# Feed-forward network of a transformer layer, moved from the projection pass into the attention steps

**Trace summary.** How to read it: one execution, slowest core, us unless ns; L and a number is a source line. 1 busy time by engine, 2 the same in 40 slices (tenths; PEclk the granted TensorE clock), 3 DMA queues, 4 the chain that set the end, 5 groups by cost and what they waited for, 6 DMA issues and landing times.

```text
span 3485.9 us, 71873 instructions
## 1 busy us (share of the span) xinstructions
PE 3330.9 (96%) x21187; PEld 1095.0 (31%) x21187; DVE 2938.9 (84%) x3381; ACT 2473.0 (71%) x4770; POOL 499.5 (14%) x425
## 2 busy tenths in 40 slices
PE   7999999979999999999999999999999999999996
PEld 3555555532222222222222222222222222222222
DVE  5555555569999999999999999999899999999992
ACT  2444444428888878787878787878787878888785
POOL 3444444420000000001010101010101000000001
PEclk9999999979999999999999999999999999999998
DMA  3222222232222222222222222231312122222211
GB/s 102 81 81 80 84 83 84 83 79 60 59 82 61 79 64 74 63 74 63 79 62 85 63 74 77 65 97 44 93 48 90 54 86 59 86 59 82 61 55 48
DMA packets 323470, 253.22 MB, mean 73 GB/s; under 512 B 126848, under 2 KB 283776, under 8 KB 323200
## 3 DMA queue, kind: packets, MB, share of 16 engines
q1 hardware_dynamic: 323200, 249.56, 24.3%
HBM read 155.06 MB, written 93.32 MB: 71 GB/s over the span
## 4 chain that ended last, share of the span: by engine, by line
PE 60%; issue 6%; DVE 5%; ACT 3%; DMA 1%; SPq 1%; ACTq 1%; POOL 0%; DVEq 0%; POOLq 0%
PE psum L907 25%; PE psum L895 20%; PE psum L123 10%; DVE minus_max L152 5%; PE psum L917 3%; ACT o_sum L978 2%; PE psum L130 1%; ACT probs L987 1%; DMA q_stack<-max_parts 0%; SPq L101 0%; ACTq L986 0%; DMA outputs<-o_sum 0%; SPq L112 0%; DMA inv_wide<-inverses 0%; SPq L103 0%
## 5 line engine op out<-in xcount | busy, mean ns | idle before, releaser
L987 ACT ACTIVATE probs<-psum 128x512 f32<-128x512 f32 x4096 | 2138.1, 606 | 521.7 <-PE psum L895 521.5
L152 DVE TENSOR_REDUCE minus_max<-psum 128x1 f32<-128x1024 f32 x2048 | 2395.9, 1217 | 109.5 <-PE psum L123 84.5
L895 PE MATMUL psum<-q_stack,k_stack 50*128 50x512 f16 x4096 | 1192.8, 383 | 64.6 <-ACT probs L987 25.8
L907 PE MATMUL psum<-probs,v_ones 128*32 128x512 f32 x8192 | 1094.1, 606 | 12.8 <-ACT o_sum L978 2.7
L123 PE MATMUL psum<-k_stack,q_stack 48*128 48x512 f16 x4096 | 984.2, 387 | 30.0 <-DVE minus_max L152 17.4
L895 PEld LDWEIGHTS psum<-q_stack,k_stack 50*128 50x128 f16 x4096 | 294.6, 94 | 1152.7 <-ACT probs L987 966.7
L1065 POOL TENSOR_TENSOR o_norm_t<-o_b,inv_wide 128x1024 f32<-128x1024 f32 x32 | 75.4, 2357 | 2170.4 <-DMA inv_wide<-inverses 2170.4
L123 PEld LDWEIGHTS psum<-k_stack,q_stack 48*128 48x128 f16 x4096 | 219.4, 93 | 406.0 <-DVE minus_max L152 305.9
L442 DVE SCALAR_TENSOR_TENSOR h_t<-psum,silu_gate 128x512 f32<-128x512 f32 x192 | 132.8, 692 | 224.4 <-ACT silu_gate L673 224.4
L564 PE MATMUL psum<-xn_high,w_half 128*128 128x512 f16 x768 | 292.5, 381 | 8.6 <-issue 8.6
L564 PE MATMUL psum<-xn_low,w_half 128*128 128x512 f16 x768 | 292.1, 380 | 0.0
(11 more groups left out here) (70 smaller groups left out, 1307.9 us busy)
## 6 DMA issues: line engine op xcount, KB each, us to landing
q_stack<-q_parts SPq DMA_DIRECT2D x768, 64.0 KB, 2.4
outputs<-o_sum SPq DMA_DIRECT2D x128, 256.0 KB, 2.2
x_t<-x SPq DMA_DIRECT2D x32, 512.0 KB, 4.4
q_parts<-parts SPq DMA_DIRECT2D x64, 256.0 KB, 2.1
gate_rows<-gate_t SPq DMA_DIRECT2D x32, 512.0 KB, 3.1
x_b<-x SPq DMA_DIRECT2D x16, 1024.0 KB, 8.7
gate_b<-gate_rows SPq DMA_DIRECT2D x16, 1024.0 KB, 10.8
o_b<-outputs SPq DMA_DIRECT2D x64, 256.0 KB
```

What stands on the lines that cost most here:

```text
L152: self.nc.vector.tensor_reduce(self.minus_max[:, half, unit:unit + 1], self.psum[:, bank:bank + 2].rearrange("p a n -> p (a n)"), AX.X, AL ...
L895: pe.matmul(psum[:, n % S_BANKS], maxima.k_stack[rows, g, kt * P:(kt + 1) * P], maxima.q_stack[rows, g, half, HEAD_AT[j]], start=True, sto ...
L907: ins = pe.matmul(psum[32 * j:32 * j + 32, O_BANK], maxima.v_ones[:, g, kt], probs[:, kt % NR, HEAD_AT[j]], start=(kt == 0), stop=(kt == K ...
L987: nc.scalar.activation(probs[:, kt % NR, j], psum[:, (PER_GROUP * s + j) % S_BANKS], ACT.Exp, scale=SCORE_SCALE).then_inc(exp_done, 1)
```

**Starting point.**

| | before |
|---|---|
| median of 3 runs | 3501.47 us (3491.15 to 3502.1) |
| profiled execution | 3487.81 us, span 3485.9 us |
| busy: TensorE (PE), VectorE (DVE), ScalarE (ACT), GpSimd (POOL) | 3330.9, 2938.9, 2473.0, 499.5 us |
| PE's share of the chain that ended last | 60%, then "issue" 6% and DVE 5% |
| exponentials, line 987 | 4096 of 606 ns |
| maxima, line 152 | 2048 of 1217 ns |
| weighted values, line 907 | 1094.1 us of PE busy time |
| hidden values split on POOL, line 496 | 192 of 1157 ns |

**Reference program.**

```python
xn = _layernorm(x, axis=-1)
s = _L0_attn_ref(xn, Wq, Wk, Wv, Wo)        # softmax(q k^T / 4) v, then @ Wo; k and v shared by 4 heads
g = _silu(_L0_ffn_ref(xn, w_gate, w_up, w_down))
# _L0_ffn_ref: weights are int32 times 1/127; (silu(xn @ wg.T) * (xn @ wu.T)) @ wd.T
return x + s * g
```

**Change tried.** The feed-forward network leaves `project`. That stage now stores the normalised, transposed x (`xn_rows`), makes k and v in one product (`wvk`), and has two sets of PSUM banks and of buffers; its weight conversion moves from VectorE to GpSimd.
In `attend` the network of a batch is cut into 32 pieces, one in each of 32 of the 64 steps: 24 of four products of 512 columns (gate or up), 8 of twelve products of 256 columns (down). A piece comes behind the second of a step's four score products and takes a bank of the same ring of 3; the weighted values move from there to the end of the step. ScalarE reads a gate or a down piece twice (tanh and a scaled copy, in place of silu) and an up piece once. GpSimd does the products and the splitting. The eight tiles of the output projection are spread over slots 3 to 19.

```diff
+            def project_rows(r, sub):
+                w = wq[:, :, (r - 1) * P:r * P] if r else wvk[:]
+                for k in range(KD):
+                    ins = pe.matmul(psum[:, proj_bank(r, sub)], w[:, k], xn_t[:, sub, k],
+                                    start=(k == 0), stop=(k == KD - 1))
+                ins.then_inc(proj_done, 1)
...
+            def step(i, sub, ahead):
+                n = 2 * i + sub
+                pe.wait_ge(xn_t_done, KD * (n + 1))
+                pe.wait_ge(v_done, n - 1 + v0)
+                project_rows(0, sub)
+                if ahead(1):
+                    turn_xn(n + 1)
+                pe.wait_ge(low_done, R * (n - 1) + low0)
+                for r in range(1, R):
+                    project_rows(r, sub)
+                turn_v(n, sub)
...
+    PROJECT = {slot: (hq, t) for hq, slots in enumerate([(3, 5, 8, 10), (13, 16, 18, 19)]) for t, slot in enumerate(slots)}
+    MIDDLE = 2
+    PIECES = {}
+    for chunk, (rows, sums) in enumerate([((0, 2, 6, 11, 14, 21, 22, 24, 26, 27, 29, 30), (34, 35, 37, 38)),
+                                          ((39, 40, 42, 43, 45, 46, 48, 49, 51, 52, 54, 55), (60, 61, 62, 63))]):
+        PIECES |= {slot: (("gate", "up")[n % 2], chunk, n // 2) for n, slot in enumerate(rows)}
+        PIECES |= {slot: ("down", chunk, n) for n, slot in enumerate(sums)}
+    S_USES = PER_GROUP * SLOTS + len(PIECES)
+    assert S_USES % S_BANKS == 0 and not set(PIECES) & set(PROJECT)
+    def score_use(b, at, j):
+        slot = at % SLOTS
+        before = sum(n < slot for n in PIECES) + (slot in PIECES and j >= MIDDLE)
+        return S_USES * (b + at // SLOTS) + PER_GROUP * slot + before + j
...
-            def scores(slot, g, half, kt, j, at):
-                n = PER_GROUP * at + j
+            pe.sem_inc(y_done, y0)
+            def scores(b, s, g, half, kt, j):
+                use = score_use(b, s, j)
                 rows = slice(j % 2 * maxima.TILE, j % 2 * maxima.TILE + ROWS)
-                pe.wait_ge(exp_done, PER_GROUP * slot + (0 if n == 0 else j - S_BANKS + 1) + exp0)
-                pe.matmul(psum[:, n % S_BANKS], maxima.k_stack[rows, g, kt * P:(kt + 1) * P],
+                pe.wait_ge(s_read, use + 1 - S_BANKS + read0)
+                pe.matmul(psum[:, score_use(0, s, j) % S_BANKS], maxima.k_stack[rows, g, kt * P:(kt + 1) * P],
                           maxima.q_stack[rows, g, half, HEAD_AT[j]],
-                          start=True, stop=True).then_inc(scores_done, 1)
+                          start=True, stop=True).then_inc(s_filled, 1)
...
+            def feed_forward(b, s, large):
+                kind, chunk, n = PIECES[s]
+                use = slot_piece_use(b, s)
+                pe.wait_ge(s_read, use + 1 - S_BANKS + read0)
+                bank = slot_piece_use(0, s) % S_BANKS
+                if kind == "down":
+                    out, tok = psum[:, bank, 0:dim], slice(n * P, (n + 1) * P)
+                    if n == 0:
+                        pe.wait_ge(h_done, KH * (CHUNKS * b + chunk + 1) + h0)
+                    if large:
+                        products = [(h_t[:, m, tok], ffn_views(w_full, KD, KH)[2][:, m]) for m in range(KH)]
+                    else:
+                        products = [(part[:, m, tok], ffn_views(w_half, KD, KH)[2][:, m])
+                                    for m in range(KH) for part in (h_high, h_low)]
+                else:
+                    out, hid, w = psum[:, bank], slice(n * P, (n + 1) * P), int(kind == "up")
+                    if kind == "gate" and n == 0:
+                        pe.wait_ge(rows_low_done, KD * (CHUNKS * b + chunk + 1))
+                    if large:
+                        products = [(ffn_views(w_full, KD, KH)[w][:, k, hid], rows_t[:, k]) for k in range(KD)]
+                    else:
+                        products = [(ffn_views(w_half, KD, KH)[w][:, k, hid], part[:, k])
+                                    for k in range(KD) for part in (rows_high, rows_low)]
+                accumulate(out, products).then_inc(s_filled, 1)
...
-                        if j == 1:
-                            if s >= LAG or not first:
-                                weighted_values(b, s - LAG)
+                        if j == MIDDLE - 1:
+                            if s in PIECES:
+                                feed_forward(b, s, large)
...
+                    if s >= LAG or not first:
+                        weighted_values(b, s - LAG)
...
+            def read_piece(b, s):
+                kind, chunk, n = PIECES[s]
+                use, bank = slot_piece_use(b, s), slot_piece_use(0, s) % S_BANKS
+                hidden = KH * (CHUNKS * b + chunk) + n
+                act.wait_ge(s_filled, use + 1)
+                if kind == "gate":
+                    half = 0.5 * WEIGHT_SCALE / XN_SCALE
+                    act.wait_ge(h_done, hidden - 1 + h0)
+                    nc.scalar.activation(gate_tanh[:, n % 2], psum[:, bank], ACT.Tanh, scale=half)
+                    nc.scalar.activation(gate_half[:, n % 2], psum[:, bank], ACT.Copy, scale=half).then_inc(s_read, 1)
+                elif kind == "up":
+                    act.wait_ge(h_done, hidden - 1 + h0)
+                    nc.scalar.activation(up_part[:, n % 2], psum[:, bank], ACT.Copy,
+                                         scale=H_SCALE / XN_SCALE).then_inc(s_read, 1)
+                else:
+                    half = 0.5 * WEIGHT_SCALE * WEIGHT_SCALE / H_SCALE
+                    act.wait_ge(gate_done, KT * b + QT * chunk + n - 1 + gate0)
+                    nc.scalar.activation(sum_tanh[:, n % 2], psum[:, bank, 0:dim], ACT.Tanh, scale=half)
+                    nc.scalar.activation(sum_half[:, n % 2], psum[:, bank, 0:dim], ACT.Copy,
+                                         scale=half).then_inc(s_read, 1)
...
-                        if kt == LAG - 1 and j == 2 and hs:
+                        act.wait_ge(s_filled, score_use(b, s, j) + 1)
...
+                        if j == MIDDLE - 1 and s in PIECES:
+                            read_piece(b, s)
...
+            def hidden_values(b, chunk, m):
+                n, buf = KH * (CHUNKS * b + chunk) + m, m % 2
+                pool.wait_ge(s_read, piece_use(b, ("up", chunk, m)) + 1 + read0)
+                nc.gpsimd.tensor_tensor(up_part[:, buf], up_part[:, buf], gate_half[:, buf],
+                                        ALU.mult).then_inc(h_step, 1)
+                pool.wait_ge(h_step, 4 * n + 1)
+                nc.gpsimd.tensor_tensor(gate_tanh[:, buf], gate_tanh[:, buf], up_part[:, buf],
+                                        ALU.mult).then_inc(h_step, 1)
+                pool.wait_ge(h_step, 4 * n + 2)
+                for out in (h_high, h_t):
+                    nc.gpsimd.tensor_tensor(out[:, m], gate_tanh[:, buf], up_part[:, buf], ALU.add).then_inc(h_step, 1)
+                pool.wait_ge(h_step, 4 * n + 4)
+                nc.gpsimd.tensor_tensor(h_low[:, m], h_t[:, m], h_high[:, m], ALU.subtract).then_inc(h_done, 1)
...
+                    kind, chunk, n = PIECES.get(s - 1, (None, 0, 0))
+                    if kind == "up":
+                        hidden_values(b, chunk, n)
+                        if n == KH - 1 and chunk == 0:
+                            split_xn(b, 1)
+                        if n == KH - 1 and chunk == 1 and not last:
+                            split_xn(b + 1, 0)
+                    if kind == "down":
+                        gate_tile(b, chunk, n)
```

More of the change, by code:

```diff
@@ L33 @@
 SCORE_SCALE = HEAD_DIM ** -0.5
+EXACT = 128
+XN_SCALE = 2.0 ** 8
+H_SCALE = 2.0 ** -8
 TERMS = [(0, 0), (1, 0), (0, 1)]
@@ L305, in project, with steps @@
-        QK_STORES = 4 * 16
-        turned0, xn_t0, v0, gate0, gate_up0, h0, h_low0, low0, down0 = 1, 1, 1, 4, 2 * KH, 2, 1, 1, 1
-        stored0 = 16
+        QK_STORES = R * 16
+        low0, v0, v_turned0, stored0 = R + 1, 2, 1, 16
         block = ctx.enter_context(nc.Block())
[L314 to L318, removed]
+        def steps(engine, step):
+            with engine.Fori(0, CHUNKS // 2 - 2) as i:
+                for sub in range(2):
+                    step(i, sub, lambda n: True)
+            for i in range(CHUNKS // 2 - 2, CHUNKS // 2):
+                for sub in range(2):
+                    step(i, sub, lambda n, c=2 * i + sub: c + n < CHUNKS)
@@ L320, in _, with proj_bank, proj_rows @@
+        def proj_bank(r, sub):
+            return 2 + R * sub + r
+        def proj_rows(r):
+            return slice(0, P) if r else K_ROWS
         @block.sync
         def _(sp):
-            sp.sem_inc(qk_stored, stored0)
+            for sub in range(2):
+                sp.sem_inc(qk_stored[sub], stored0)
+                sp.sem_inc(xn_stored[sub], stored0)
             sp.sem_inc(v_stored, stored0)
-            sp.sem_inc(gate_stored, stored0)
             for half in range(maxima.HALVES):
@@ L326, in _, with load_x @@
                 sp.sem_inc(maxima.max_in[half], maxima.MAX_IN0)
```

(185 more changed lines are left out.)

388 lines of the change are left out of this document (160 added, 228 removed).

**Estimate beforehand.** The prediction took TensorE to set the projection's pace and become the attention steps' only limit. From 3501 us, - 455 + 480 - 64 + 32 - about 19 gave 3475 us, range 3390 to 3575 us.

**After the run.** Change in run time: +15.0%.

The kernel after takes 4021.74 us (median of 4 runs, 4018.16 to 4024.58), the kernel before 3496.63 us beside it. The ratio is 1.1501, with a 95% interval of 1.1475 to 1.1527. The range given was 3390 to 3575 us.

A forecast was written before the change was run, and what follows sets the result against it.

The forecast's parts named there:

- 480 us of network work: Feed-forward work on TensorE, about 15 us a chunk over 32 chunks, moves from the projection to the attention steps, almost none removed.
- The projection's part: In the first stage, a chunk falls from 22.2 us to about 7.2 us of TensorE work plus waiting, giving back about 455 us.
- The 25 us: In the projection, copies and splits between the engines show as 0.8 us of waiting a chunk, 25 us in all.
- 2 us a batch of new waits: In the attention steps, pieces share three score banks with the exponentials, adding 2 us a batch, 32 us in all.
- The strongest way to the slower side: In the attention steps, ScalarE's about 185 us a batch holds banks back; waits 7 us a batch instead of 2, about 3555 us.
- the 64 us: In the attention steps, TensorE alone becomes the limit and 4 us a batch of mutual waiting is recovered, 64 us.
- some 10 us a batch of losses: In the attention steps before the change, TensorE and VectorE waiting for each other, some 10 us a batch, should partly close.

**Why the prediction was wrong.**

The prediction was a sum on 3501 us: 455 us back from the projection and about 19 us for smaller conversions and a merged product, 480 us of network work moved into the attention steps, 64 us recovered there, 32 us of new waits, in all 3475 us. The measured time is 4021.7 us.

1. **The projection's part was right, and somewhat small.** The first exponential starts 493 us earlier (286.7 us, where it was 779.5 us), and 455 + 19 = 474 us were forecast. The 25 us that the sum took off for waiting between the engines, 0.8 us a chunk, weren't needed: TensorE is busy for 140 of 140 us in the middle of that stage.

2. **The step that failed is "2 us a batch of new waits" in the attention steps, taken from the sharing of the score banks.** 31 us a batch more were lost, and they came from a place that the sum didn't look at: the order of SyncE's and GpSimd's programs. The load of the next chunk's normalised x stands in SyncE's queue behind transfers that wait for later steps of the attention. GpSimd has the splitting of these rows ahead of the gate tiles (its products on what ScalarE has read of a down piece), so it stands on the load (684.7 us, 32 times) with ready work behind it; ScalarE, with two buffers, stands on the gate tiles (471.7 us, 31 times, 15.2 us each); the score banks aren't read meanwhile, and TensorE (430.4 us, 31 times) and VectorE stop too. This is the main cause of the measured outcome: with the two loads placed eight steps earlier in SyncE's program and nothing else changed, the kernel took 3522.6 us, so 499 of the 525 us between before and after are these stops and what follows from them. With one of the two loads earlier it took 3812.0 us, and with GpSimd's gate tiles ahead of the splitting 3824.0 us, with the wait moved to TensorE's gate product. GpSimd's speed isn't the cause: with both loads early it does the same work, 1736.9 us of busy time against 1734.6 us. The Trainium skill, on its page "Perfetto Trace Analysis", section "Per-engine timelines", calls ScalarE, VectorE and GpSimd strict FIFOs; the trace agrees, with the tile that could begin at 1640.1 us and began at 1662.7 us.

3. **The clock followed the stops, and cost about 69 of the 499 us.** The granted clock is 0.93 in the attention steps after the change, and 1.00 before it and with both loads early. In 24 us that hold one stop of TensorE, of 17.2 us, it is 0.74, and in the 7 us after these, in which TensorE was busy throughout, 0.68: a mixture of its two levels, 1.2 and 2.4 GHz. The same products (four of 512 columns for scores and maxima, twelve of a down piece) took 1.96 us shortly before that stop, from 1644.27 to 1646.23 us, and 3.72 us right behind it, from 1665.00 to 1668.72 us. Over the whole run TensorE is busy for 3325.0 us after the change and for 3256.2 us with both loads early, with the same 20867 products: 69 us more, or 2.2 us for each of 31 stops. With one of the two loads earlier, and 15 stops left, it is 3288.6 us, 32 us more, again 2.2 us a stop. The other 430 us are TensorE's idle time, 693.2 us against 263.0 us. The Trainium skill's page "TensorE: Matmul & The Clock Gate", section "What's actually happening", says that the throttled clock is the default and that activity releases it; these windows agree, with 0.68 right behind the stop and 1.00 in the 28 us after that.

4. **The strongest way to the slower side named the wrong engine.** It was ScalarE's work, exponentials and two reads of a piece, holding the score banks, 5 us a batch more, with 3555 us. In the stops ScalarE did hold the banks, but because it stood still, not because it was full: with both loads early all of its work is still there and 499 us are gone. With a gate piece's bank freed after the first read besides, the kernel took 3515.1 us instead of 3522.6 us, so the second read's hold on the bank is worth about 7 us. What the exponentials' hold costs wasn't tested.

5. **Nothing of the 64 us was recovered, net.** The sum counted on some 10 us a batch of losses between TensorE and VectorE, of which 4 would come back. TensorE's own idle time in the attention steps was 88 of 2656 us before, about 5.5 us a batch, and with both loads early it is 182 of 3160 us, about 11.5 us a batch. With both loads early the attention steps take 3192 us from the first exponential to the last, 521 us more than before, where 480 - 64 + 32 = 448 us were expected. A step without a piece and without other turns takes 2.39 us, as before, though VectorE waits 574 us in all. The weighted values of such steps before, and then with both loads early (TensorE, start and length):

```profile
1672.64 1.06 PE L907 MATMUL psum<-probs,v_ones 128*32 128x512 f32 x8
1675.03 1.06 PE L907 MATMUL psum<-probs,v_ones 128*32 128x512 f32 x8
1677.42 1.06 PE L907 MATMUL psum<-probs,v_ones 128*32 128x512 f32 x8
```

```profile
1779.05 1.06 PE L870 MATMUL psum<-probs,v_ones 128*32 128x512 f32 x8
1781.44 1.07 PE L870 MATMUL psum<-probs,v_ones 128*32 128x512 f32 x8
1783.83 1.06 PE L870 MATMUL psum<-probs,v_ones 128*32 128x512 f32 x8
```

VectorE has two maxima in each of these steps, and takes them there without a gap, with both loads early:

```profile
1780.69 8.39 DVE L162 TENSOR_REDUCE minus_max<-psum 128x1 f32<-128x1024 f32 x7 [0.31 <-PE psum L133]
```

That is 1.2 us each, or 2.4 us for two, so VectorE has no slack in these steps; it waits in the others. My reading is that the slack of the steps with a piece can't be carried into the others, since the products for the maxima have two pairs of banks only; that wasn't tested. In steps with a tile of the output projection the new place of the weighted values leaves a gap of about 1.1 us ahead of the tile. With them put back in all 32 steps without a piece the kernel took 3521.6 us, no less than with both loads early alone; put back in six steps with a tile it took 3501.3 us, 21 us less, though in its profiled execution the eight tiles came no closer together (53.4 us from the first to the last in the median batch, 53.6 us with both loads early alone), so the gain isn't shown to be those gaps. The rest of the 73 us between 521 and 448 isn't settled.

With both loads early and the weighted values put back in six steps the kernel is level with the kernel before (1.0022, 1.0009 to 1.0036), not faster: in no version that was run did moving the work pay, even apart from the stops.

**What to carry to other kernels.**

When work moves into a full loop, sum the busy times, but also walk through each engine's program in order and ask for every wait what ready work stands behind it, and who needs that. Follow a load back to its place in the queue that issues it: here a load whose own condition was long met came late because it stood behind transfers that waited. In this profile, engines that were all well below full, with one long wait that came twice a batch, pointed to order and not to throughput. The stops' price is more than the waits themselves: compare TensorE's busy time for the same products as well.

**What the runs showed that was not expected.**

ScalarE's tanh takes the same time as its exponential and its copy at 128x512 (601, 607 and 601 ns with both loads early), and the whole run of the kernel after has one table load, of 1283 ns, though tanh and exponentials alternate throughout. The projection alone moves 284 GB/s with the DMA engines at 0.92, and TensorE is still busy all the time.
